# Attention loop of a decoder layer: paired exponentials, head transposes before the next scores, query projection in the second half

### What does this kernel compute?

```python
def _L0_xattn_ref(Q, K, V, mask, W_q, W_k, W_v, W_o):
    q = (Q @ W_q.T).reshape(B, -1, NUM_HEADS, D_HEAD).transpose(0, 2, 1, 3)
    k = (K @ W_k.T).reshape(B, -1, NUM_HEADS, D_HEAD).transpose(0, 2, 1, 3)
    v = (V @ W_v.T).reshape(B, -1, NUM_HEADS, D_HEAD).transpose(0, 2, 1, 3)
    scores = jnp.einsum('bhqd,bhkd->bhqk', q, k) / np.sqrt(D_HEAD)
    e = jnp.exp(jnp.clip(scores, -50.0, 50.0))     # shortened: masked_softmax; the mask
    attn = e / jnp.sum(e, axis=-1, keepdims=True)  # multiplies rows of the result here
    out = jnp.einsum('bhqk,bhkd->bhqd', attn, v)
    out = out.transpose(0, 2, 1, 3).reshape(B, -1, NUM_HEADS * D_HEAD)
    return out @ W_o.T
x = _layernorm(x + _L0_xattn_ref(x, ctx_1024, ctx_1024, mask_BxS_bf1, ...))
```

### What does the change do?

On TensorE the head transposes of the pair before are moved ahead of the next pair's first scores, and the query projection from the loop's first half to its second. On ScalarE the two exponentials of each batch stand next to each other, with the evacuations behind them. On VectorE the second half's clip of each pair's first batch moves from the head of an iteration to the end of the one before. Two semaphore counts follow the new order.

```diff
--- before.py
+++ after.py
@@ -389,18 +389,16 @@
             exp_half(1)
             for n in range(PAIRS):
                 exp_half(4 * n + 2)
-                if n >= 1:
-                    os_evac(n - 1, 1)
                 exp_half(4 * n + 3)
+                os_evac(n, 0)
+                if n >= 1:
+                    ot_evac(n - 1)
+                if n + 1 < PAIRS:
+                    exp_half(4 * n + 4)
+                    exp_half(4 * n + 5)
+                    os_evac(n, 1)
                 if n + 3 < PAIRS:
                     query_evac(n + 3)
-                os_evac(n, 0)
-                if n + 1 < PAIRS:
-                    exp_half(4 * n + 4)
-                if n >= 1:
-                    ot_evac(n - 1)
-                if n + 1 < PAIRS:
-                    exp_half(4 * n + 5)
 
             def x_scale(n):
                 act.wait_ge(scales_ready, 1 if n < EARLY else 2)
@@ -638,8 +636,8 @@
             need(kw)
             mark(v.tensor_scalar(Wt[:, :, :], Wf[:, :, :], -1.0, None, ALU.max))
             clip_half(0)
+            clip_half(1)
             for n in range(PAIRS):
-                clip_half(4 * n + 1)
                 if n >= 2:
                     residual(n - 2)
                 clip_half(4 * n + 2)
@@ -652,6 +650,8 @@
                     clip_half(4 * n + 4)
                 if n >= 2:
                     x2_max(n - 2)
+                if n + 1 < PAIRS:
+                    clip_half(4 * n + 5)
 
             def scales(lo, hi):
                 s = slice(2 * lo, 2 * hi)
@@ -811,8 +811,8 @@
                     pe.wait_ge(s1_ready, n + 1)
                 else:
                     pe.wait_ge(q_ready, n)
-                if n >= 5:
-                    pe.wait_ge(ot_ready, n - 4)
+                if n >= 4:
+                    pe.wait_ge(ot_ready, n - 3)
                 mm(query_bank(n), Wq, x1T[:, 2 * n:2 * n + 2, :].rearrange("p b t -> p (b t)")).then_inc(q_proj, 1)
 
             def score(b):
@@ -855,7 +855,7 @@
 
             def to_heads(n):
                 pe.wait_ge(on_ready, n + 1)
-                pe.wait_ge(q_ready, min(n + 5, PAIRS))
+                pe.wait_ge(q_ready, min(n + 4, PAIRS))
                 if n >= 1:
                     pe.wait_ge(ot_ready, n)
                 for bb in range(2):
@@ -887,18 +887,17 @@
             pe.wait_ge(vx_set, 4)
             for n in range(PAIRS):
                 score(2 * n + 1)
+                weigh_half(4 * n)
+                weigh_half(4 * n + 1)
+                if n >= 1:
+                    to_tokens(n - 1)
+                    to_heads(n - 1)
+                if n + 1 < PAIRS:
+                    score(2 * n + 2)
+                weigh_half(4 * n + 2)
+                weigh_half(4 * n + 3)
                 if n + 3 < PAIRS:
                     project(n + 3)
-                weigh_half(4 * n)
-                weigh_half(4 * n + 1)
-                if n >= 1:
-                    to_tokens(n - 1)
-                if n + 1 < PAIRS:
-                    score(2 * n + 2)
-                if n >= 1:
-                    to_heads(n - 1)
-                weigh_half(4 * n + 2)
-                weigh_half(4 * n + 3)
                 if n >= 1:
                     out_project(n - 1)
```

More of the change, by code:

```diff
@@ L391, in _ @@
                 exp_half(4 * n + 2)
-                if n >= 1:
-                    os_evac(n - 1, 1)
                 exp_half(4 * n + 3)
-                if n + 3 < PAIRS:
-                    query_evac(n + 3)
                 os_evac(n, 0)
-                if n + 1 < PAIRS:
-                    exp_half(4 * n + 4)
                 if n >= 1:
@@ L402, in _ @@
                 if n + 1 < PAIRS:
+                    exp_half(4 * n + 4)
                     exp_half(4 * n + 5)
+                    os_evac(n, 1)
+                if n + 3 < PAIRS:
+                    query_evac(n + 3)
             def x_scale(n):
@@ L889, in _ @@
                 score(2 * n + 1)
-                if n + 3 < PAIRS:
-                    project(n + 3)
                 weigh_half(4 * n)
@@ L895, in _ @@
                     to_tokens(n - 1)
+                    to_heads(n - 1)
                 if n + 1 < PAIRS:
                     score(2 * n + 2)
-                if n >= 1:
-                    to_heads(n - 1)
                 weigh_half(4 * n + 2)
                 weigh_half(4 * n + 3)
+                if n + 3 < PAIRS:
+                    project(n + 3)
                 if n >= 1:
```

### What does the profiler show before the change?

How to read it: one execution, slowest core, us unless ns; L and a number is a source line. 1 busy time by engine, 2 the same in 40 slices (tenths; PEclk the granted TensorE clock), 3 DMA queues, 4 the chain that set the end, 5 groups by cost and what they waited for, 6 DMA issues and landing times.

```text
span 179.4 us, 4848 instructions
## 1 busy us (share of the span) xinstructions
PE 115.2 (64%) x1898; PEld 85.7 (48%) x1898; DVE 137.7 (77%) x380; ACT 104.6 (58%) x201; POOL 74.5 (42%) x111
## 2 busy tenths in 40 slices
PE   0061964576748386889998998797624866666450
PEld 0051543576736164667766776675402543333230
DVE  6999789998797613346687777788758899999941
ACT  3890495000016646665866667656584899998540
POOL 3489999991046500111332313303211055555552
PEclk9999999697899967899999999999995799999965
DMA  3796498000000000000000000000000000000001
GB/s 95 262 420 266 116 295 238 22 0 4 0 0 0 5 0 0 4 0 4 4 4 0 5 4 0 4 0 4 2 4 0 0 30 25 22 23 24 28 29 58
DMA packets 3807, 8.97 MB, mean 50 GB/s; under 512 B 677, under 2 KB 1830, under 8 KB 3658
## 3 DMA queue, kind: packets, MB, share of 16 engines
q1 hardware_dynamic: 3786, 8.67, 14.3%
HBM read 6.75 MB, written 1.13 MB: 44 GB/s over the span
## 4 chain that ended last, share of the span: by engine, by line
PE 32%; DVE 31%; ACT 22%; issue 11%; POOL 2%; ACTq 0%; DVEq 0%; POOLq 0%
PE PA L738 16%; PE PB L738 11%; ACT Tz L358 8%; DVE KM L545 7%; DVE sm L681 5%; DVE U L673 4%; DVE st L485 2%; DVE U L694 2%; ACT U L325 2%; ACT x L310 2%; PE PB L928 2%; ACT X L305 2%; PE PB L862 1%; ACT U L365 1%; ACT P L303 1%
## 5 line engine op out<-in xcount | busy, mean ns | idle before, releaser
L358 ACT ACTIVATE Tz<-PA 128x1024 f32<-128x1024 f32 x32 | 32.7, 1028 | 18.9 <-PE PA L738 18.9
L593 DVE TENSOR_SCALAR Tz<-Tz 128x1024 f32<-128x1024 f32 x32 | 22.3, 696 | 18.5 <-ACT Tz L358 18.5
L738 PE MATMUL PA<-QT,KM 32*128 32x128 f32 x512 | 19.9, 294 | 6.4 <-ACT Tz L358 6.4
L738 PEld LDWEIGHTS PA<-QT,KM 32*128 32x128 f32 x512 | 17.1, 196 | 9.8 <-issue 9.8
L545 DVE TENSOR_SCALAR KM<-KT,rowmask 128x512 f32<-128x512 f32 x16 | 19.2, 1287 | 1.6 <-ACT KT L315 1.6
L928 PE MATMUL PB<-Ws,U 128*128 128x128 f32 x64 | 10.8, 304 | 12.9 <-ACT U L434 12.9
L255 POOL COPY vx<-Vc 128x128 f32<-128x128 f32 x16 | 5.7, 356 | 32.0 <-PE PB L738 31.3
L310 ACT ACTIVATE x<-x,nb,rs 128x128 f32<-128x128 f32 x12 | 5.0, 483 | 22.9 <-POOL nb L268 22.9
L738 PE MATMUL PB<-Tz,vx 128*32 128x128 f32 x512 | 18.1, 284 | 0.0
L738 PEld LDWEIGHTS PB<-Tz,vx 128*32 128x32 f32 x512 | 13.6, 113 | 3.7 <-issue 2.5
L928 PEld LDWEIGHTS PB<-Ws,U 128*128 128x128 f32 x64 | 7.4, 150 | 16.2 <-ACT U L434 16.2
(11 more groups left out here) (106 smaller groups left out, 264.9 us busy)
## 6 DMA issues: line engine op xcount, KB each, us to landing
Tz<-kpad SPq DMA_DIRECT2D x1, 2048.0 KB, 11.3
U<-xrev SPq DMA_DIRECT2D x4, 256.0 KB, 4.1
x1T<-ctxT SPq DMA_DIRECT2D x2, 512.0 KB, 7.2
xp<-xprm SPq DMA_DIRECT2D x1, 1024.0 KB, 11.6
out<-U SPq DMA_DIRECT2D x8, 128.0 KB, 1.9
Wf<-wfn SPq DMA_DIRECT2D x1, 768.0 KB, 9.7
U<-U SPq DMA_DIRECT2D x2, 384.0 KB, 8.0
Ws<-heads_w SPq DMA_DIRECT2D x1, 384.0 KB, 6.4
```

The costliest lines, as they stand in the source:

```text
L358: a.activation(Eb[:, u % 4, :], PA[:, 1024 * (u % 2):1024 * (u % 2) + 1024], ACT.Exp, scale=float(DH) ** -0.5).then_inc(exped, 1)
L593: v.tensor_scalar(Eb[:, u % 4, :], Eb[:, u % 4, :], E50, EM50, ALU.min, ALU.max).then_inc(clipped, 1)
L738: return t.matmul(o, l, r, start=start, stop=stop)
```

### How long did it take before?

| what | value |
|---|---|
| median of 3 runs | 181.95 us (181.29 to 181.96) |
| the profiled execution, its own time | 181.18 us |
| its span in the trace | 179.4 us |
| busy share of PE, DVE, ACT, POOL | 64%, 77%, 58%, 42% |
| exponentials (L358), 32 | 32.7 us, 1028 ns each; idle before them 18.9, ended by PE's PA |
| clips (L593), 32 | 22.3 us, 696 ns each; idle before them 18.5, ended by the exponentials |
| head transposes (L862), the two of a pair | 0.44 us |
| granted TensorE clock, mean | 0.923 of full speed |
| the chain that ended last | PE 32%, DVE 31%, ACT 22%, issue 11% |

### Faster or slower?

Slower: a run takes 0.76% more time than it did.

Over 20 runs each the changed kernel takes 182.97 us (median, 182.02 to 185.67), the kernel before 181.92 (179.91 to 184.19). The ratio is 1.0076, 95% interval 1.0046 to 1.0106, so the change costs 0.76%, about 1.4 us. The ratio leaves out the runs that lie over 1.5% above the fastest of their kernel; over all 20 runs the medians differ by 1.05 us and the means by 1.3.

What follows compares the result with a forecast made beforehand. No engine is full; a loop binds at 7.18 us a pair. Six pairs at about +0.5 give +3.1, pair 0 and the end give back about 0.7: +2.4 on 181.95; forecast 184.2 us, range 182.6 to 185.6.

Steps and rivals of the forecast that it cites:

- No engine is full, the turn binds: Attention stretch: scores, two exponentials, then the next scores form a loop that binds, 3.59 us a batch, 7.18 a pair.
- Two exponentials back to back save 0.26 us a batch: Attention loop: without evacuations between exponentials, the next scores could start 2.16 instead of 2.42 us after the scores' end.
- The head transposes hold one turn in two: One batch per pair: scores wait for normalisation and head transposes, starting near 3.2 us, 0.78 later; about +0.5 a pair.
- Token transposes ready when the clip ends: Held batch: token transposes, needed by the reciprocal, move earlier and are ready about when the clip ends, at 1.81 us.
- The projection has room in the second half: Loop's second half: PE seems to have just room for the query projection moved there; no time was added for it.
- The first pair and the loop's end give back 0.7: Pair 0 and the loop's end have no wait for head transposes and give back about 0.7 us.

### Why was the prediction right in direction, and where its size was off?

The main cause of the measured 1.0076 is one wait. A turn here is the time from one batch's exponentials to the next batch's, and a pair of batches has two: the held turn, in which the change puts the head transposes ahead of the next scores, and the free turn. The change puts the head transposes of the pair before ahead of the next scores in TensorE's list, and these transposes need a normalisation that VectorE ends only 0.53 us after the two exponentials are done. The scores of one batch in two then start 0.82 us later than the exponentials allow, and the held turn takes 4.14 instead of 3.59 us; the granted clock is 1.00 all through these turns, before and after. With the head transposes put back behind the scores, TensorE's list otherwise as changed (and their evacuation between two exponentials), the kernel took 0.9891 of the time before (0.9798 to 0.9984); with the head transposes moved ahead alone it took 1.0313 (1.0245 to 1.0380). The same part, taken out and put in, moves the time both ways. So the prediction had the cause and the direction; the term that it mis-sized is the delay by the head transposes, +0.78 us in each held turn where 0.54 was measured, and what it had the first pair and the end give back was not what the traces show either.

- *No engine is full, the turn binds.* It did: VectorE's share went from 77 to 76% and the others stayed, while the time rose.
- *Two exponentials back to back save 0.26 us a batch.* They saved 0.27: the free turn is 3.32 against 3.59 us. With the head transposes behind the scores and the projection ahead of them, so that mainly the pairing was left of the change, the turns were 3.59 and 3.32 and the kernel took 0.9883 of the time before (0.9815 to 0.9951); its 3.59 is a turn in which an evacuation still stands between two exponentials.
- *The head transposes hold one turn in two.* They did, but the step that sized it was too long: the prediction added clip, reciprocal, product, a handover of 0.15 and transposes of 0.44 end to end and had the scores start 3.2 us after those before had ended, 0.78 later than then. Measured: 2.96, so 0.54 later. The product ended 2.54 us after the scores' end instead of 2.66: the prediction's own terms (1.81, 0.36, 0.42) give 2.59, and the reciprocal began 0.61 us after the clip began, though the clip's record is 0.70 long. The transposes began 0.06, not 0.15, after the product; and the scores 0.36, not 0.44, after the transposes began. So a pair lost 0.27 us instead of 0.52, and six pairs 1.6 instead of 3.1. (Its sum, 181.95 + 2.4, is 184.35; the forecast says 184.2.)
- *Token transposes ready when the clip ends.* They were: in a held turn of the changed kernel they ended 0.21 us ahead of the clip, and the reciprocal began 0.12 us behind them (100.87, 101.08 and 100.99 us). This works because the projection had moved away: put back ahead of the weighings, it stretched the held turn to 4.68 us, and the kernel took 1.0145 of the time before (1.0095 to 1.0195).
- *The projection has room in the second half.* It has: in the free turn the scores start 0.14 us after the exponentials, as ever. But behind the scores it and the head transposes share a PSUM bank, and when the transposes came behind the scores, the projection had to wait for their evacuation (it began 0.12 us after the weighings ahead of it had ended); that turn took 3.73 us instead of 3.59. The Trainium skill, page "PSUM — Partial Sum Buffer", section "PSUM bank collisions raise a hardware error", asks for semaphores that guard PSUM by bank and quadrant, in the simple version by bank, and not by address; the kernel's wait is of that kind, and no run here left it out.
- *The first pair and the loop's end give back 0.7.* In the one comparison with TensorE at half clock in the first pair of both kernels they gave back 0.25. In the other trace of the changed kernel it was 1.19, but there the clock was full only after the change, so that number mixes the two; no trace shows the kernel before at full clock there. The two traces of the changed kernel show a granted clock of 0.50 (1.2 GHz) from 70 to 72 us with 9.95 us for the first pair, and 1.00 (2.4 GHz) with 9.02; the kernel before had 0.50 and 10.04. In both traces of the changed kernel TensorE had been idle for 1.7 us ahead of that pair's first scores. The Trainium skill, page "TensorE: Matmul & The Clock Gate", Part 1, says that its activity gate passes either half of the clock pulses or all of them, 1.2 or 2.4 GHz, and that how much of a kernel runs at the lower one varies from run to run; the two traces agree.

So six pairs at +1.6 and 0.25 given back make +1.35 us in the loop, where the prediction had +2.4. That this lies so near the ratio's 1.4 is in part luck, as the profiles also differ outside the loop. From the last exponential to the end it is 56.2 us before, 56.6 and 56.5 after; ahead of the first exponential it is 66.4 before, 66.4 and 66.8 after. Between the trace before and the first one after, the 0.4 behind the loop falls together with the granted clock from 140 to 145 us, 0.85 before and 0.73 after; but the kernel with the projection ahead of the scores and the head transposes behind has 57.5 us there and is the fastest by its median, 180.78. Whether the loop's order moves that clock was not settled.

### What carries over to other kernels?

Before an operation is moved ahead of another in an in-order list, follow what it waits for through the other engines: TensorE had the time for two transposes here, but not for the clip and the two VectorE steps that they stand behind. The two halves of such a change should be timed apart: pairing the exponentials gained 0.27 us a batch, and the moved transposes lost 0.82 in every second one. And when one trace moves by another amount than many runs do, compare the granted clock of the stretch before looking for a second cause.

### What did the runs show of the hardware that was not expected?

- Neighbouring VectorE instructions that don't need each other's result overlap in their records: the reciprocal started 0.61 us after a clip whose record is 0.70 us long, and the clip after the product started 0.34 us after a product of 0.42 us. The records of clip, reciprocal and product add up to 1.47 us, and from the clip's start to the product's end it was 1.42.
- TensorE's transposes started 0.06 us after the end of the VectorE product that they waited for, while scores started 0.14 us after the exponential that they waited for.
- One instruction list at half and at full clock: the first pair took 9.95 and 9.02 us, its first scores 2.09 and 1.17.
